# Sampled attention by head groups, with its projection between batches and the second experts' first weights split earlier

**Trace summary.** The page is one execution under the profiler, slowest core; times in us unless marked ns, Lnnn a source line. Parts: engine busy times, 40 slices in busy tenths (PEclk is TensorE's granted clock), DMA queues, the critical chain, the costliest instruction groups (busy, mean ns, idle before and its releaser), DMA issues.

```text
span 679.2 us, 9803 instructions
## 1 busy us (share of the span) xinstructions
PE 530.1 (78%) x3268; PEld 426.0 (63%) x3268; DVE 512.7 (75%) x919; ACT 336.8 (50%) x643; POOL 408.4 (60%) x278
## 2 busy tenths in 40 slices
PE   5659999999999520893244588997868999999996
PEld 3437888767787410892134577886856677777774
DVE  4797999888998470793477799998347678877876
ACT  3605555665777240662065688772144444434431
POOL 3795677776999045076002888898314566667653
PEclk9998999999999555897565555555767999999999
DMA  9906000000001201600944001111000000000001
GB/s 329 305 9 181 1 1 0 1 0 1 0 1 28 97 24 55 190 25 27 278 62 48 1 27 34 32 32 39 11 3 0 1 0 1 1 0 1 0 1 31
DMA packets 44342, 32.01 MB, mean 47 GB/s; under 512 B 19736, under 2 KB 35821, under 8 KB 43902
## 3 DMA queue, kind: packets, MB, share of 16 engines
q1 hardware_dynamic: 42862, 28.76, 15.2%
q0 software_dynamic: 1280, 1.83, 0.9%
q10 hardware_dynamic: 144, 0.72, 0.3%
HBM read 25.56 MB, written 6.41 MB: 47 GB/s over the span
## 4 chain that ended last, share of the span: by engine, by line
PE 50%; DVE 21%; POOL 12%; issue 9%; ACT 4%; DMA 3%; POOLq 0%; DVEq 0%; SPq 0%; ACTq 0%
PE ps L1514 13%; PE ps L1515 12%; PE ps L1516 12%; POOL steps L612 6%; DVE mx L940 4%; PE ps L1856 2%; POOL hat L589 2%; DVE ps L1300 2%; PE ps L1543 2%; POOL chosen_rows L525 2%; DVE att L1286 1%; PE ps L1497 1%; DVE hh L1139 1%; PE ps L1696 1%; PE ps L1653 1%
## 5 line engine op out<-in xcount | busy, mean ns | idle before, releaser
L581 POOL TENSOR_TENSOR pTl<-pT,pTh 128x512 fp32r<-128x512 f32 (+1 forms) x102 | 130.6, 1294 | 38.4 <-ACT pTh L706 23.3
L512 POOL TENSOR_TENSOR hl<-hraw,hh 128x512 fp32r<-128x512 f32 x48 | 67.8, 1414 | 64.4 <-DVE hh L1139 64.4
L705 ACT ACTIVATE pT<-ps 128x512 f32<-128x512 f32 (+1 forms) x102 | 61.3, 601 | 58.9 <-DVE ps L1000 56.0
L877 ACT ACTIVATE sg<-ps,late 128x512 f32<-128x512 f32 x64 | 43.9, 689 | 72.7 <-PE ps L1516 72.7
L612 POOL TENSOR_TENSOR steps<-hat,aseg 128x2080 f32<-128x2080 f32 x16 | 73.8, 4613 | 3.5 <-DVE att L1286 2.9
L1481 DVE SCALAR_TENSOR_TENSOR hraw<-ps,late,sg 128x512 f32<-128x512 f32 x64 | 47.6, 745 | 32.4 <-ACT sg L877 32.3
L1848 PE MATMUL ps<-keyT,qblk 128*128 128x49 f32 x256 | 56.5, 408 | 17.2 <-issue 7.4
L1012 DVE TENSOR_TENSOR ps<-ps,pT 128x512 f32<-128x512 f32 x100 | 69.0, 690 | 0.4
L940 DVE TENSOR_REDUCE mx<-ps 128x1 f32<-128x512 f32 (+2 forms) x64 | 60.5, 970 | 10.3 <-PE ps L1543 10.2
L1848 PEld LDWEIGHTS ps<-keyT,qblk 128*128 128x128 f32 x256 | 56.3, 333 | 18.3 <-issue 12.9
L706 ACT ACTIVATE pTh<-ps 128x512 fp32r<-128x512 f32 (+1 forms) x102 | 61.1, 599 | 0.0
(11 more groups left out here) (255 smaller groups left out, 1341.4 us busy)
## 6 DMA issues: line engine op xcount, KB each, us to landing
w<-in_w SPq DMA_DIRECT2D x3, 2048.0 KB, 11.4
vwin<-window_values SPq DMA_DIRECT2D x64, 52.0 KB
ctxT<-in_ctxT SPq DMA_DIRECT2D x3, 1024.0 KB, 9.8
chosen_rows<-blank SPq DMA_DIRECT2D x1, 1440.0 KB, 7.8
xg<-chosen_rows SPq DMA_DIRECT2D x8, 144.0 KB, 2.2
expert_rows<-blank SPq DMA_DIRECT2D x1, 1024.0 KB, 10.7
late<-in_late SPq DMA_DIRECT2D x1, 963.0 KB, 12.9
early<-in_early ACTq DMA_DIRECT2D x1, 705.5 KB, 6.1
```

Of the source, the lines that this page charges most:

```text
L512: pool.tensor_tensor(hl[:, n % 2, c, :], hraw[:, c, :], hh[:, n % 2, c, :].bitcast(F32), ALU.subtract).then_inc(s_hlp, 1)
L581: pool.tensor_tensor(pTl[0:n, j % NPB, :], pT[0:n, j % NPB, :], pTh[0:n, j % NPB, :].bitcast(F32), ALU.subtract).then_inc(s_pl, 1)
L705: act.activation(pT[0:n, j % NPB, :], ps[0:n, j % 3, :], ACT.Exp).then_inc(s_p, 1)
```

**Old kernel.**

| what | value |
|---|---|
| time, median of 3 runs | 680.13 us (679.16 to 680.18) |
| the profiled execution | 681.09 us, its span 679.2 us |
| busy PE / DVE / POOL / ACT over the span | 530.1 / 512.7 / 408.4 / 336.8 us |
| sampled attention, offsets to last projection | about 341 to 499 us of the span |
| dense experts | about 516 us to the end |

**Task.**

```python
def _L1_xattn_ref(k, v, q, mask, Wk, bk, Wv, bv, Wq, bq, Woff, boff, Wo, bo):
    B, M, D, H, NK = (4, 256, 128, 16, 5)
    K, V, Qp = k @ Wk.T + bk, v @ Wv.T + bv, q @ Wq.T + bq
    off = Qp @ Woff.T + boff                       # one offset per token, head and sample
    ...
    loc_x = jnp.mod(ref + off + loc, sign_lens[:, None, None, None])
    xg = loc_x / (key_len - 1) * 2.0 - 1.0
    ix = ((xg + 1.0) * key_len - 1.0) / 2.0
    x0 = jnp.floor(ix); dx = ix - x0
    i0 = x0.astype(jnp.int32); i1 = i0 + 1
    sk = 0.5 * ((1 - dx) * gather(Kh, i0) + dx * gather(Kh, i1))   # linear between two rows, 5 samples
    sv = 0.5 * ((1 - dx) * gather(Vh, i0) + dx * gather(Vh, i1))
    attn = softmax(einsum('bhqd,bhqkd->bhqk', Qh / math.sqrt(HD), sk))
    ctx = einsum('bhqk,bhqkd->bhqd', attn, sv)
    return ctx @ Wo.T + bo

def _L1_ffn_ref(x, Wr, br, W1, b1, W2, b2, W3, b3):
    ...                                            # w: softmax over the two best of eight
    for e in range(8):
        h = silu(xt @ W1[e] + b1[e]) * (xt @ W2[e] + b2[e])
        y = y + (h @ W3[e] + b3[e]) * cw[:, e:e + 1]
```

**Change tried.** The 128 partitions of a block are reordered from (token, head) to (head group, token, head in group): 4 groups of 4 heads, 32 partitions each. The scores of a block are then four products of 32 x 32 (a group's 32 channels by 8 tokens x 4 heads), so ScalarE spreads a query over 4 heads and not 16 (8 instructions in place of 32 for a pair of batches, of the same size). The sample positions are stored and loaded per group, with four DMAs where there was one. The weights have 64 columns for a block (52 and 12 zeros), so that one turn on TensorE serves two blocks: 4 turns for a batch and not 8, and a copy of 512 columns on 128 partitions, not of 1024 on 52; the values are multiplied in two halves. The distances move from GpSimd to ScalarE (13 instructions of 80 elements for a pair of batches, then one Relu of 1040). VectorE weights the last batch itself. The projection of one token tile follows every second batch, and its first half is added on VectorE inside the loop. One of four segment passes moves from ahead of the loop into it; the test for the window runs after the first pass. Two additions of biases move from VectorE to GpSimd. ScalarE splits the high parts of the first dense expert's weights ahead of the loop, GpSimd the low parts; their buffers no longer share space with the loop's.

```diff
@@ -43,11 +43,15 @@
 NBATCH = NBLK // BB
 QG = QB * BB
 NPAIR = NBATCH // 2
-RING = 6
+RING = 4
 BEHIND = 3
 WIN = 49
 LEAD = 21
 SEG = 4
+HG = H // SEG
+PG = P // SEG
+WROW = 64
+BESIDE = 1960
 HOP = 12
 SW = HOP + 1
...
@@ -203,6 +206,9 @@
             gTh, gTl = se("gTh", [E, T], F32R), se("gTl", [E, T], F32R)
             expert_row = se("expert_row", [E, E, P], F32R)
             b2h, b2l = se("b2h", [E, D], F32R), se("b2l", [E, D], F32R)
+            se("beside_near", [P, BESIDE])
+            wsplit = se("wsplit", [P, 2, 2, 3, F], F32R)
+            wh, wl = wsplit[:, :, 0, :, :], wsplit[:, :, 1, :, :]
         steps = sb("steps", [P, 2 * KF])
...
@@ -219,13 +225,13 @@
             xb = sn("xb", [P, NBLK, NK])
             seg = sn("seg", [P, NBLK, NK])
             one_seg = sn("one_seg", [P, SEG, NBLK * NK])
-            hat = sn("hat", [P, RING, KS])
-            qblk = sn("qblk", [P, 2, 2 * QG, H])
+            hat = sn("hat", [P, RING, 2, KS])
+            qblk = sn("qblk", [P, 2, 2 * QG, HG])
             sc5 = sn("sc5", [P, 2, 2 * BB * NK])
             aseg = sn("aseg", [P, 2, SEG, 2 * BB * NK])
-            att = sn("att", [P, 2, FOLDED, BB])
-            attT = sn("attT", [FOLDED, 2, BB, P])
-            vwin = sn("vwin", [FOLDED, 3, BB, D])
+            att = sn("att", [P, 2, BB, WROW])
+            attT = sn("attT", [P, 2, BB // 2, P])
+            vwin = sn("vwin", [P, 3, BB // 2, D])
             own = sn("own", [P, T, H // SEG])
             wo4 = sn("wo4", [P, H // SEG, D])
         hatw = steps[:].rearrange("p (a n) -> p a n", a=2)
...
@@ -429,30 +443,36 @@
             for h in range(NH):
                 sp.wait_ge(s_pos, h + 1)
                 ts = slice(NTH * h, NTH * (h + 1))
-                sp.dma_start(xpos.rearrange("(i p) j -> p i j", p=P)[:, ts, :], xq[:, ts, :]).then_inc(s_xst, 16)
-                sp.wait_ge(s_xst, 16 * (h + 1))
+                for m in range(SEG):
+                    sp.dma_start(xpos[m, :, :].rearrange("(i p) j -> p i j", p=P)[:, ts, :],
+                                 xq[:, ts, m * HG * NK:(m + 1) * HG * NK]).then_inc(s_xst, 16)
+                sp.wait_ge(s_xst, 16 * SEG * (h + 1))
                 for k in range(2 * h, 2 * h + 2):
-                    sp.dma_start(xb[:, k * n:(k + 1) * n, :],
-                                 bass.AP(xpos.tensor, k * n * QB * HK, [[NK, P], [QB * HK, n], [1, NK]])).then_inc(s_xb[k], 16)
+                    for m in range(SEG):
+                        sp.dma_start(xb[m * PG:(m + 1) * PG, k * n:(k + 1) * n, :],
+                                     bass.AP(xpos.tensor, (m * T + k * n * QB) * HG * NK,
+                                             [[NK, PG], [QB * HG * NK, n], [1, NK]])).then_inc(s_xb[k], 16)
             sp.wait_ge(s_flag, 1)
             near = sp.value_load(flag[0:1, 0:1], min_val=0, max_val=1)
             with sp.If(near == 1):
                 for g in range(NBATCH):
                     if g >= 3:
-                        sp.wait_ge(s_av, g - 2)
-                    for m in range(SEG):
-                        sp.dma_start(vwin[m * SW:(m + 1) * SW, g % 3, :, :],
-                                     bass.AP(vtab.tensor, (g * QG + m * HOP) * D, [[D, SW], [QB * D, BB], [1, D]])
-                                     ).then_inc(s_vw[g % 3], 16)
+                        sp.wait_ge(s_av, 2 * (g - 2))
+                    for o in range(2):
+                        for m in range(SEG):
+                            at = o * WROW + m * SW
+                            sp.dma_start(vwin[at:at + SW, g % 3, :, :],
+                                         bass.AP(vtab.tensor, (g * QG + o * QB + m * HOP) * D,
+                                                 [[D, SW], [2 * QB * D, BB // 2], [1, D]])).then_inc(s_vw[g % 3], 16)
             with sp.Else():
                 sp.wait_ge(s_near, 1)
-                sp.wait_ge(s_qb, 2 * H)
-                sp.wait_ge(s_hat, 8)
+                sp.wait_ge(s_qb, 2 * HG)
+                sp.wait_ge(s_hat, 2)
                 sp.wait_ge(s_wo4, H // SEG)
                 for k in range(4):
-                    sp.wait_ge(s_xb[k], 16)
+                    sp.wait_ge(s_xb[k], 16 * SEG)
                 for c in range(NC):
...
@@ -498,8 +518,6 @@
             def experts_lows():
-                low_weights(0, UPS)
-                low_weights(0, DOWN)
                 low_weights(1, UPS)
                 expert_rows()
...
@@ -583,21 +601,16 @@
             send_rows()
             for e in range(E):
                 send_results(e)
-            def distance(g):
-                pool.wait_ge(s_seg, g // (NBATCH // 4) + 1)
-                pool.tensor_tensor(hat[:, g % RING, :].rearrange("p (w j) -> p w j", w=SW),
-                                   la("hops").unsqueeze(2).to_broadcast([P, SW, BB * NK]),
-                                   seg[:, g * BB:(g + 1) * BB, :].rearrange("p b k -> p (b k)").unsqueeze(1).to_broadcast(
-                                       [P, SW, BB * NK]), ALU.subtract).then_inc(s_dist, 1)
-            for g in range(4):
-                distance(g)
+            pool.tensor_tensor(la("boff"), la("boff"), la("point"), ALU.add).then_inc(s_bias0, 1)
+            pool.memset(att[:, :, :, FOLDED:WROW], 0.0).then_inc(s_zero, 1)
+            pool.wait_ge(s_xn, 3 * TT)
+            pool.tensor_tensor(xres[:], xres[:], la("bo").unsqueeze(1).to_broadcast([P, TT, D]), ALU.add).then_inc(s_bias0, 1)
             pool.wait_ge(s_flag, 1)
             near = pool.value_load(flag[0:1, 0:1], min_val=0, max_val=1)
             with pool.If(near == 1):
-                pool.wait_ge(s_xst, 16 * NH)
+                low_weights(0, UPS)
+                low_weights(0, DOWN)
+                pool.wait_ge(s_xst, 16 * SEG * NH)
                 for u in range(NPAIR):
                     pool.wait_ge(s_attn, u + 1)
@@ -607,19 +620,15 @@
                     pool.wait_ge(s_aseg, u + 1)
                     for v in range(2):
                         g = 2 * u + v
+                        if g == NBATCH - 1:
+                            break
                         if g >= 2:
                             pool.wait_ge(s_at, g - 1)
-                        pool.tensor_tensor(hatw[:, g % 2, :].rearrange("p (s w j) -> p s w j", s=SEG, w=SW),
-                                           hat[:, g % RING, :].rearrange("p (w j) -> p w j", w=SW).unsqueeze(1).to_broadcast(
-                                               [P, SEG, SW, BB * NK]),
-                                           aseg[:, u % 2, :, v * BB * NK:(v + 1) * BB * NK].unsqueeze(2).to_broadcast(
-                                               [P, SEG, SW, BB * NK]), ALU.mult).then_inc(s_hw, 1)
-                        if g + 4 < NBATCH:
-                            if g >= 2:
-                                pool.wait_ge(s_hw, g - 1)
-                            distance(g + 4)
+                        pool.tensor_tensor(*weighted(g), ALU.mult).then_inc(s_hw, 1)
             with pool.Else():
+                low_weights(0, UPS)
+                low_weights(0, DOWN)
                 for k in range(2):
                     pool.wait_ge(s_kvst[k], 16 * ((NC + 1 - k) // 2))
...
@@ -788,12 +792,23 @@
                 act.wait_ge(s_qp, h + 1)
                 act.activation(qpT[:, h * HALF:(h + 1) * HALF], ps[:, 2 + h, :], ACT.Identity,
                                bias=la("bq_col")).then_inc(s_qps, 1)
-            def hats(g):
-                act.wait_ge(s_dist, g + 1)
-                act.activation(hat[:, g % RING, :], hat[:, g % RING, :], ACT.Abs).then_inc(s_hat, 1)
-                act.wait_ge(s_hat, 2 * g + 1)
-                act.activation(hat[:, g % RING, :], hat[:, g % RING, :], ACT.Relu, bias=la("ones")[:, 0:1],
+            def distances(u, rows):
+                act.wait_ge(s_seg, u // 2 + 1)
+                if u >= RING:
+                    act.wait_ge(s_hw, 2 * (u - RING) + 2)
+                n = BB * NK
+                at = seg[:, 2 * u * BB:2 * (u + 1) * BB, :].rearrange("p (v b) k -> p v (b k)", v=2)
+                for w in rows:
+                    last = act.activation(hat[:, u % RING, :, w * n:(w + 1) * n], at, ACT.Abs, scale=-1.0,
+                                          bias=la("hops")[:, w:w + 1])
+                if w == SW - 1:
+                    last.then_inc(s_hat, 1)
+            def hats(u):
+                act.wait_ge(s_hat, 2 * u + 1)
+                act.activation(hat[:, u % RING, :, :], hat[:, u % RING, :, :], ACT.Relu, bias=la("ones")[:, 0:1],
                                scale=-1.0).then_inc(s_hat, 1)
             def queries(p, heads):
@@ -802,16 +817,18 @@
                     act.wait_ge(s_near, 2 * p - 2)
                 for h in heads:
                     act.activation(qblk[:, p % 2, :, h], qpT[:, p * 2 * QG:(p + 1) * 2 * QG], ACT.Identity,
-                                   scale=la("head_rows")[:, h:h + 1]).then_inc(s_qb, 1)
```

(163 more changed lines are left out.)

11 lines of the change are left out of this document (5 added, 6 removed).

**Forecast.** VectorE was to keep setting the loop's pace, about 6.4 us a batch, with the gain in the tail: 12 us saved less 1.5 us taken back, so 680 - 10.5 = 669.5 us, between 661 and 676.

**Outcome.** The kernel needs nearly the same time, 0.48% less.

The changed kernel took 677.12 us (median of 5 runs, 675.07 to 679.47) beside 680.13 us before: ratio 0.9952, 95% interval 0.9932 to 0.9972. That is 3.0 us faster, where 10.5 us were forecast and 676 us was the end of the range. The profiled execution took 679.41 us, its span 677.4 us.

The account below looks back on a forecast made before the run.

Parts of the forecast that it names:

- the 1.5 us taken back: In the forecast's sum: 1.5 us subtracted from the gain for added VectorE work and a lower TensorE clock as the experts start.
- VectorE's work alone: Inside the loop: a segment pass and the first half of the residual sum, estimated to add about 3.5 us.
- an earlier start: Loop start one or two microseconds earlier, returning only part of VectorE's added work; more position DMAs limit it.
- the 12 us saved in the tail: From the last softmax to the last projection: 28.8 us before, about 16 us after, counted as 12 us saved.
- the pace of the loop: In the loop: VectorE keeps its main work per batch, so the pace of about 6.4 us a batch hardly changes.
- the eight tiles: In the loop's tail: seven of eight tiles projected already, leaving one tile's projection, half of 4.05 us.
- VectorE's weighting of the last batch: After the last softmax: VectorE weights one batch itself beside one GpSimd weighting of 4.61 us.
- The first expert's weights are split ahead of the loop: Ahead of the loop: the early split gains nothing, since the routing on VectorE gates the first expert.
- the products of 32 x 32 did not overlap: On TensorE in the loop: at several times the 128x128 cost, pace over 8 us, about 695 us; slower 0.06.

**Why the change gave 3 us and not 10.5.**

The main cause: after the change, GpSimd's and ScalarE's preparations for the second expert (splitting its first weights, and GpSimd's small copies for the gates, which are the routing's weights for each token) fell into the first chunks of the dense experts and held up VectorE there. The gates came late, TensorE paused for 2.2 us, and its granted clock then fell from 1.00 to 0.50, from 2.4 to 1.2 GHz, for 10 us of the profiled execution. From the first Silu (the experts' activation) to the end it took 168.51 us in place of 161.59, 6.9 us longer. With these preparations moved out of those chunks the pause shrank to 0.3 us, the clock stayed up, the stretch took 161.83 us and the kernel 671.58 us in place of 677.12: 5.5 of the 7.5 us that are missing from the forecast. With them left where they were, but TensorE given 12 redundant products to fill the pause, the clock stayed up too, and the kernel took 673.57 us. Neither run changes the sampled attention, so the clock fell for the pause and not for TensorE's lighter load ahead of it.

Two terms of the forecast's sum failed. The first is the 1.5 us taken back for more work on VectorE and a lower clock as the experts start: VectorE's work alone, put at 3.5 us less 1 to 2 us for an earlier start, uses it up, so the clock stood at nothing in the sum, and the stretch from the first Silu to the end grew by 6.9 us. The second is the 12 us saved in the tail, the stretch from the last softmax to the last projection: it saved 6.8 us. Step by step:

- VectorE was to keep the pace of the loop, and its added work was to cost about 3.5 us, in part paid by a start 1 to 2 us earlier. The pace held: VectorE was busy for 14.59 of 15 us (14.48 before). From the stage's first turn to the weights of the last softmax it took 137.84 us, not 135.10: the start came 0.34 us later, and the loop grew by 2.40 us. That the added work is these 2.4 us fits the size forecast; no run isolates it.
- The tail was to fall from 28.8 us to about 16, taken as 12 us saved. The idea was right: with token tiles projected between the batches it fell from 27.99 to 21.19 us, though five of the eight tiles were projected at the last softmax, not seven. The step that failed took VectorE's weighting of the last batch as work done beside GpSimd's, at no time of its own: it took 5.46 us, ending 2.2 us after GpSimd's own, and held up the sum of the batch before. So the last sum ended 12.3 us after the last softmax and not 9.2 (0.9 of the 3.1 us is a small product of GpSimd ahead of the weighting that the forecast left out), and the last projection came 8.9 us after that sum, not about 6.8: TensorE took up the last batch 3.0 us after its sum, having first the values of the batch before and that batch's tile to do. With the product given back to GpSimd, in a row with its other one, the last sum ended as late, but the last projection came 6.6 us after it, since the batch before was out of the way: the tail was 19.0 us. With both this and the second expert's preparations moved, the kernel took 668.55 us.
- The first expert's weights are split ahead of the loop, and this was to gain nothing, since the routing gates the first expert. The time bears this out, but by luck. The routing does gate the first expert, and it was itself slowed by the split: with GpSimd splitting weights beside it, a product of 64 elements on VectorE took 1.20 us, and 0.22 us with GpSimd idle. Moving the split gained 3.8 us there. It lost 5.3 us in the traces from the first Silu to the end (of executions of 679.41 and 675.49 us), because ScalarE's and GpSimd's work for the second expert stayed behind and now met the first casts. With only the split put back the kernel took 676.62 us, the same within the noise.
- A gain that was not forecast: 2.3 us between the last projection and the layer norm. Before, VectorE stood idle for 2.87 us ahead of the last residual sum, released by nothing that the profile shows, right behind its last instruction in the branch of the near path; now the sum of the middle tiles also stands behind that branch, ahead of a wait for TensorE. That leaving the branch costs this time is argued from the order of the instructions; no run isolates it.
- The kernel was to end slower if the products of 32 x 32 did not overlap and cost several times those of 128 x 128. They do overlap: the 64 instructions of a batch, each 0.28 us long in its record, took 1.53 us together, where 16 of 128x128 took 3.62 us at the same clock.

The Trainium skill, SBUF — State Buffer, section "Who interferes with whom", says that a VectorE instruction with two SBUF inputs contends with a GpSimd instruction that reads SBUF; the section "SBUF: two separate sides" says that whichever of them starts first has the shared port pair for the whole instruction. The trace agrees in both places: the weighting that ended 2.2 us after GpSimd's end at 480.23, and the routing's products of 1.20 and 0.22 us. The Trainium skill says in the first of these sections, too, that a reduction on VectorE never contends on this chip; here the loop's sums took 2.31 us beside GpSimd's products all along.

Open: how long the half clock lasts after such a pause differs between executions: 10 us in the changed kernel, about 3.4 us with the product given back to GpSimd (after the same 2.19 us), and about 3.4 us in the kernel before, where the pause of 2.22 us (517.0 to 519.2) had another cause. This would fit the changed kernel's spread of 675.07 to 679.47 us, but only one of those executions was traced, at 679.41 us, 2.3 us above the median, so the 6.9 us need not hold for the others.

**What to carry to other kernels.**

Work that is moved off a crowded stage leaves the rest of its queue to slide into the next one: follow each engine's queue to the first place where it meets the critical engine again, and place the remainder there by hand. Before an operation is given from GpSimd to VectorE to run "beside" it, look whether it reads two SBUF tensors: here the two weightings ended one after the other, and the sum behind them in VectorE's queue waited too. And look for short pauses in TensorE's work: here one of 2.2 us was followed by 10 us at half clock, and filling it with redundant products made the kernel 3.5 us faster.

**What was not expected of the hardware.**

- A product of 128x64 elements on VectorE took 0.22 us alone and up to 1.21 us with GpSimd at work, a cast of 128x512 elements 0.42 and up to 1.37 us; a sum over 2080 elements took 2.31 us either way.
- After pauses of 2.19 to 3.15 us at the experts' start TensorE's granted clock fell to its lower level, for 3 to 10 us, in all four kernels that had one there (before, changed, split put back, product given back to GpSimd); in the three where it was short or filled, the clock stayed at 1.00.
- Four stores of sample positions in place of one cost SP about 0.5 us each, and the last one of a half landed about 4 us after its issue (2.6 us for the single one, the median of two); VectorE's first segment pass then stood 6.47 us waiting for the positions to be loaded back, which kept the start from coming earlier.
